# Two feed-forward parts on TensorE: block products placed between low-rank products, the low-rank output issued one token tile later, and a wait per inner tile

**Trace summary.** One profiled execution on the slowest core, in us unless ns is written; L12 is line 12 of the kernel. 1 busy time (PEld: TensorE's weight loads), 2 busy tenths in 40 slices (PEclk: granted clock), 3 DMA queues, 4 the chain that ended last, 5 costly groups with the idle time before them and its releaser, 6 DMA issues.

```text
span 2612.5 us, 50034 instructions
## 1 busy us (share of the span) xinstructions
PE 2412.5 (92%) x15564; PEld 1260.0 (48%) x15564; DVE 1913.5 (73%) x3023; ACT 1469.3 (56%) x2479; POOL 1641.6 (63%) x1312
## 2 busy tenths in 40 slices
PE   7999989997999999999999999999999999999996
PEld 3444444443554455554545554555445455555553
DVE  8666744445777778777777787787777778777777
ACT  6334422124666666666666666666666666666663
POOL 3344425556767666677666676777667677667664
PEclk9999999999999999999999999999999999999998
DMA  8000100101222222222222222222222222222233
GB/s 253 13 25 22 28 21 1 40 16 54 61 58 63 59 57 63 56 55 59 59 60 59 55 55 55 63 60 61 60 63 55 63 56 55 59 59 61 58 80 113
DMA packets 347492, 151.17 MB, mean 58 GB/s; under 512 B 296096, under 2 KB 317600, under 8 KB 346944
## 3 DMA queue, kind: packets, MB, share of 16 engines
q1 hardware_dynamic: 345344, 146.52, 22.8%
q10 hardware_dynamic: 2112, 4.19, 0.5%
HBM read 75.13 MB, written 8.40 MB: 32 GB/s over the span
## 4 chain that ended last, share of the span: by engine, by line
PE 26%; DVE 24%; issue 14%; POOL 7%; ACT 4%; DVEq 1%; POOLq 0%; ACTq 0%
PE bank L1840 17%; PE bank L1832 8%; DVE x_sb L1703 5%; DVE region L1666 4%; DVE y_sum L1726 4%; DVE region L1662 3%; DVE x_sb L1690 2%; DVE x_sb L1709 2%; DVE region L1673 2%; ACT region L1517 2%; POOL x_sb L1416 2%; POOL v_lo L1410 1%; POOL w_stage L828 1%; ACT region L1486 1%; DVE bank L1685 1%
## 5 line engine op out<-in xcount | busy, mean ns | idle before, releaser
L1840 PE MATMUL bank<-xnT_hi,w_hi 128*128 128x512 f16 x1024 | 390.3, 381 | 46.4 <-ACT region L1486 38.7
L1726 DVE TENSOR_TENSOR y_sum<-bank,y_sum 128x512 f32<-128x512 f32 x512 | 336.6, 683 | 88.6 <-PE bank L1832 88.5
L1840 PE MATMUL bank<-xnT_lo,w_hi 128*128 128x512 bf16 x1024 | 389.4, 380 | 0.0
L1840 PE MATMUL bank<-xnT_hi,w_lo 128*128 128x512 f16 x1024 | 389.4, 380 | 0.0
L1393 POOL TENSOR_TENSOR region<-region 128x512 bf16<-128x512 f32 x128 | 176.5, 1379 | 327.2 <-ACT region L1512 327.2
L1840 PE MATMUL bank<-xsum_hi,w_hi 128*128 128x512 f16 x768 | 295.1, 384 | 81.8 <-ACT region L1486 81.8
L1832 PE MATMUL bank<-ow_hi,x_sb 128*128 128x512 f16 x1024 | 351.6, 384 | 4.1 <-DVE x_sb L1720 3.5
L838 POOL TENSOR_TENSOR w_lo<-w_stage,w_hi 128x1792 bf16<-128x1792 f32 x64 | 230.0, 3594 | 118.8 <-ACT w_hi L834 118.7
L1840 PE MATMUL bank<-xsum_hi,w_lo 128*128 128x512 f16 x768 | 295.1, 384 | 0.0
L1840 PE MATMUL bank<-xsum_lo,w_hi 128*128 128x512 bf16 x768 | 295.1, 384 | 0.0
L1405 POOL TENSOR_TENSOR region<-region 128x512 bf16<-128x512 f32 x128 | 193.0, 1508 | 80.1 <-ACT region L1517 80.1
(11 more groups left out here) (258 smaller groups left out, 5858.2 us busy)
## 6 DMA issues: line engine op xcount, KB each, us to landing
w_stage<-proj_w_dram SPq DMA_DIRECT2D x128, 256.0 KB, 2.8
ow_stage<-out_w_dram SPq DMA_DIRECT2D x32, 256.5 KB, 2.7
w_stage<-w_dram SPq DMA_DIRECT2D x24, 224.0 KB, 2.6
x_spill<-x_sb SPq DMA_DIRECT2D x4, 1024.0 KB, 3.9
x_sb<-x_dram SPq DMA_DIRECT2D x3, 1024.0 KB, 11.2
region<-gate_q_dram SPq DMA_DIRECT2D x5, 512.0 KB, 10.2
region<-up_q_dram SPq DMA_DIRECT2D x5, 512.0 KB, 9.3
region<-down_q_dram SPq DMA_DIRECT2D x5, 512.0 KB, 4.4
```

The source lines that it names most:

```text
L1726: nc.vector.tensor_tensor(yt, bank[C_BANK[n % 2]][:], yt, ALU.add).then_inc(y_done, 1)
L1840: mm = nc.tensor.matmul(out[:], w, a, start=n == 0 and not onto, stop=n == len(pairs) - 1, skip_group_check=onto)
```

**Starting point.**

| | us |
|---|---|
| median of three runs | 2615.2 |
| the profiled execution | 2614.34 |
| its span | 2612.5 |
| TensorE busy | 2412.5 (92%) |
| VectorE busy | 1913.5 (73%) |
| GpSimd busy | 1641.6 (63%) |
| ScalarE busy | 1469.3 (56%) |
| layer 0, until the first matmul of layer 1's feed-forward part | 350.5 |
| layer 1's feed-forward part | 350.5 to about 600 |

**Task.**

```python
def _qlinear(x, q, scale, A, Bm):          # layer 0: a quantised matrix and a low-rank part
    w = (q.astype(jnp.float32) - Q_ZERO) * (scale * Q_STEP)[:, None]
    y = jnp.einsum('bsh,oh->bso', x, w)
    return y + LR_SCALE * (x @ A @ Bm)
g = _qlinear(x, gate_q, gate_scale, gate_A, gate_B)      # 512 -> 1376, rank 32
u = _qlinear(x, up_q, up_scale, up_A, up_B)
h = jax.nn.silu(g) * u
return _qlinear(h, down_q, down_scale, down_A, down_B)   # 1376 -> 512
...
h = jax.nn.relu(jnp.einsum('bsh,hi->bsi', hidden_states, up_w)) ** 2     # layer 1: 512 -> 1024
shared_out = jnp.einsum('bsi,ih->bsh', h, down_w)
...
return _layernorm(shared_out + routed_out, ln_gamma, ln_beta)
...
x = L0_attn_x
xn = _layernorm(x, axis=-1)
x = x + _L0_attn_ref(xn, ...) + _L0_ffn_ref(xn, ...)
xn = _layernorm(x, axis=-1)
x = x + _L1_attn_ref(xn, ...) + _L1_ffn_ref(xn, ...)
```

**Change tried.** In layer 0 the low-rank product of h and the block products become three small functions. The first token tile's block product over inner tiles 0 to 8 stands between the low-rank products of tiles 0 to 8 and those of tiles 9 and 10; its own tiles 9 and 10 come behind. The low-rank output matmul of a token tile is issued behind the block product of the next token tile. At the start of a block, the token product waits for three of the four scaled tiles of the block before, the first gate product for the fourth, and the second gate product for the low-rank addition, in place of the full sum. In layer 1 the down product of the first token tile waits for h_lo tile by tile.

```diff
--- before.py
+++ after.py
@@ -726,13 +726,15 @@
                 Ah, Al = w0["A_hi"], w0["A_lo"]
                 if first:
                     pe.wait_ge(chunk_done, A_READY)
-                wait(pe, scaled_done, TPB * j)
+                wait(pe, scaled_done, TPB * j - 1 if not first else 0)
                 split_products(bank[XA][:], [p for k in range(KT) for p in passes(
                     Ah[:, k * P:(k + 1) * P], Al[:, k * P:(k + 1) * P], xh[k], xl[k])]).then_inc(xa_done, 1)
                 for o in range(OT0):
                     rows = slice(o * P, (o + 1) * P)
-                    if o < 2:
-                        wait(pe, x_done, TPB * j)
+                    if o == 0:
+                        wait(pe, scaled_done, TPB * j)
+                    if o == 1:
+                        wait(pe, xl_done, TPB * j)
                     if first and o % 2 == 0:
                         pe.wait_ge(chunk_done, GATE_READY[o // 2])
                     wait(pe, gs_done, upto(j, o - 2))
@@ -762,26 +764,46 @@
                 if first:
                     pe.wait_ge(chunk_done, DOWN_READY)
                     pe.wait_ge(qkv_out, 2)
-                for o in range(OT0):
-                    wait(pe, h_lo_done, upto(j, o))
-                    A = slice(GU_COLS + o * R3, GU_COLS + (o + 1) * R3)
-                    for n, (w, a) in enumerate(passes(Ah[:, A], Al[:, A], h_hi[:, o, :], h_lo[:, o, :])):
-                        mm = nc.tensor.matmul(bank[HA][0:R3, :], w, a, start=(o == 0 and n == 0),
-                                              stop=(o == OT0 - 1 and n == 2))
-                mm.then_inc(xa_done, 1)
-                for i in range(TPB):
+                def down_rank(os):
+                    for o in os:
+                        wait(pe, h_lo_done, upto(j, o))
+                        A = slice(GU_COLS + o * R3, GU_COLS + (o + 1) * R3)
+                        for n, (w, a) in enumerate(passes(Ah[:, A], Al[:, A], h_hi[:, o, :], h_lo[:, o, :])):
+                            mm = nc.tensor.matmul(bank[HA][0:R3, :], w, a, start=(o == 0 and n == 0),
+                                                  stop=(o == OT0 - 1 and n == 2))
+                    if o == OT0 - 1:
+                        mm.then_inc(xa_done, 1)
+
+                def down_main(i, os):
                     ts = slice(i * P, (i + 1) * P)
-                    if i < 2:
-                        wait(pe, gs_done, upto(j, OT0 - 1))
-                    else:
-                        wait(pe, scaled_done, TPB * j + i - 1)
-                    split_products(bank[OUT_MAIN[i % 2]][:], [(a[:, o, ts], w0["down"][:, o, :]) for o in range(OT0)
-                                                              for a in (h_hi, h_lo)]).then_inc(dm_done, 1)
+                    if os[0] == 0:
+                        if i < 2:
+                            wait(pe, gs_done, upto(j, OT0 - 1))
+                        else:
+                            wait(pe, scaled_done, TPB * j + i - 1)
+                    for o in os:
+                        for n, a in enumerate((h_hi, h_lo)):
+                            mm = nc.tensor.matmul(bank[OUT_MAIN[i % 2]][:], a[:, o, ts], w0["down"][:, o, :],
+                                                  start=(o == 0 and n == 0), stop=(o == OT0 - 1 and n == 1))
+                    if os[-1] == OT0 - 1:
+                        mm.then_inc(dm_done, 1)
+
+                def down_low(i):
+                    ts = slice(i * P, (i + 1) * P)
                     wait(pe, stack_done, 3 * j + 3)
                     if i >= 2:
                         wait(pe, xl_done, TPB * j + i - 1)
                     nc.tensor.matmul(bank[OUT_LOW[i % 2]][:], stack[2][:, ts], w0["B"][0:R3, 2 * INT0P:],
                                      start=True, stop=True).then_inc(dl_done, 1)
+
+                down_rank(range(OT0 - 2))
+                down_main(0, range(OT0 - 2))
+                down_rank(range(OT0 - 2, OT0))
+                down_main(0, range(OT0 - 2, OT0))
+                for i in range(1, TPB):
+                    down_main(i, range(OT0))
+                    down_low(i - 1)
+                down_low(TPB - 1)
 
             block_of_tokens(0)
             with pe.Fori(1, NBLK) as j:
@@ -1186,11 +1208,14 @@
 
                 def down(i):
                     ts = slice(i * P, (i + 1) * P)
-                    if i == 0:
-                        wait(pe, h_lo_done, OT1 * (j + 1))
                     wait(pe, y_done, TPB * j + max(i - 1, 0))
-                    products(bank[DOWN_BANK[i % 2]][:], [p for o in range(OT1) for p in passes(
-                        h_hi[:, o, ts], h_lo[:, o, ts], *w1_tile(W1_DOWN, o, D, 0, D))]).then_inc(down_mm, 1)
+                    for o in range(OT1):
+                        if i == 0:
+                            wait(pe, h_lo_done, OT1 * j + o + 1)
+                        for n, (w, a) in enumerate(passes(h_hi[:, o, ts], h_lo[:, o, ts], *w1_tile(W1_DOWN, o, D, 0, D))):
+                            mm = nc.tensor.matmul(bank[DOWN_BANK[i % 2]][:], w, a, start=(o == 0 and n == 0),
+                                                  stop=(o == OT1 - 1 and n == 2))
+                    mm.then_inc(down_mm, 1)
 
                 fc2(0)
                 for i in range(TPB):
```

**Estimate beforehand.** TensorE was taken to set the pace in both feed-forward parts, so only its waits could be won. The terms 7.4 - 3.8 - 5.0 + 5.2 were given as about 3.5 us gained: 2611.7 us, 8 in 10 between 2606 and 2618.

**Effect.** New time over old: 0.9975, so close to no change.

The changed kernel took 2608.67 us, the median of 17 runs (2604.62 to 2613.1), beside 2615.09 us of the kernel before, also 17 runs (2613.06 to 2619.47): a ratio of 0.9975 with a 95% interval of 0.9968 to 0.9983, so 6.4 us or 0.25% faster. The profiled execution took 2608.67 us.

The account below looks back on a forecast made before the run.

Parts of the forecast that it names:

- what layer 0's waits give: Layer 0, low-rank product of the last inner tile: three waits for h_lo go, counted as 7.4 us gained.
- what three block boundaries cost: Layer 0, between blocks: first gate product waits 1.9 us for the last scaled tile; 3 to 4.3 us lost, counted 3.8.
- what layer 0's end costs: End of layer 0: VectorE's later addition shifts GpSimd's four additions, delaying the next phase's first matmul; about 5 us lost.
- what layer 1's waits give: Layer 1, down product: four waits for h_lo go; 4.5 to 6 us gained, counted 5.2, one saving possibly lost again.
- The waits for h_lo go, both of them: Both feed-forward parts: 18 block products (3.9 us) and 21 matmuls (4.5 us) put in front cover waits of 7.0 and 5.3 us.
- The attention part is untouched: Attention, the larger share of the kernel: no change of time counted.
- The way to slower: Layer 1's gains vanish into GpSimd waits, the longer gap costs clock: about 2618.5 us; slower by over 0.2% 0.13.

Follow-up runs that it names:

- layer 1's part alone: The kernel before with only layer 1's first down product waiting for h_lo tile by tile; 2612.06 us (10 runs), ratio 0.9990 to the kernel before.
- layer 0's part alone: The changed kernel with layer 1's down product as before, so only the layer 0 changes; 2613.63 us (10 runs), ratio 0.9995 to the kernel before.

**Why the prediction was right, and where its terms were off.**

The prediction was a gain of 3.5 us (2611.7 us, 8 in 10 between 2606 and 2618), with a time within 0.2% of the kernel before as the likeliest outcome. The time was 2608.67 us, inside the range, but the gain was 6.4 us, 0.25%, beyond that outcome and nearly twice the forecast. The forecast added four terms: what layer 0's waits give, what three block boundaries cost, what layer 0's end costs, and what layer 1's waits give. As written, 7.4 - 3.8 - 5.0 + 5.2, they make 3.8 and not 3.5 us. In the profiled executions they measured 7.46 - 2.04 - 4.45 + 6.86, and the attention part, put at nothing, gave back 2.2 us: 5.7 us in all. So the waits and costs that were named were where they were forecast, both costs were smaller and layer 1's gain larger, and that a slower attention part hid some of this was luck.

The main cause: TensorE sets the pace in both feed-forward parts, and the change put other products in front of its waits for h_lo, the low half of h that VectorE makes. In layer 1 four waits, 5.3 us in all, are gone from the trace, and that part became 6.86 us shorter. In layer 0 three waits, 7.0 us in all (7.46 us counted from matmul to matmul), are gone too. With the placement of the block products undone they came back as 7.0 us, and layer 1 began 10.5 us later, 1.2 us of it from the start of the kernel and 1.7 from a stretch at a lower clock. But layer 0 kept only 1.0 us of it, since the same change issues the low-rank output a token tile later. With the outputs of tiles 1 to 3 put back at once behind their own tiles, layer 1 began 8.19 us earlier than with the whole change, and the kernel took 2600.13 us (4 runs) in place of 2608.67.

- **The waits for h_lo go, both of them.** Right. The matmuls put in front (18 in layer 0, 21 in layer 1) were longer than the longest wait (2.5 and 1.3 us), and no rest of either was left.
- **The end of layer 0 pays about 5 us.** Right in kind; it measured 4.45 us. The idle time in front of layer 1's first matmul went from 4.10 to 8.55 us, because VectorE works in order: it adds up tile 2 only after a later low-rank output, the division of layer 0's small softmax stands behind that addition, and GpSimd's four additions of the result to x (4.5 us) stand behind the division. With the outputs of tiles 1 to 3 put back at once the idle time was 4.84 us.
- **Each block boundary pays 1 to 1.4 us.** Mis-sized. The wait in front of the gate product is 1.3 to 1.41 us where 1.9 was forecast, and the wait of 0.65 us (0.81 from matmul to matmul) in front of the token product is gone. What a boundary lost, read from gate product to gate product (the first from the start of the kernel), was 0.63, 0.71 and 0.70 us, 2.0 us in all where 3 to 4.3 were forecast. The forecast shifted VectorE's whole order by one tile. But the scaling of a tile needs no low-rank output and was done before it, so the addition of tile 2 started 0.53 us after its low-rank output where it had been 0.81 before, and the scaling of tile 3 started 0.14 us after the last step of the softmax division. It ended 4.46 us after the low-rank output behind the block product started, not 4.9. Layer 0's sum is 7.46 - 2.04 - 4.45 = 0.97 us, and the trace has 1.0; the forecast had -1.4.
- **Layer 1 gives 4.5 to 6 us, since one saving may go back into the wait for the rectified tile.** The discount was not needed. That wait, for VectorE to read a product out through the relu, was one of 4.83 us and is now 3.08 and 1.09 us, less in all; with layer 1's part alone it was 4.7. The four waits removed are 5.96 us from matmul to matmul. What the part gained hung on the granted clock as well, which the forecast left out here: it gained 6.86 us with the whole change, and 3.82 with layer 1's part alone, where the same four waits went and products at a lower clock took 2.7 us more.
- **The attention part is untouched.** Right for its code, wrong for its time: it took 2.2 us longer in the profiled execution. At its start the granted clock differed from run to run. With layer 1's part alone it was 0.77 over the first 15 us and 0.86 over the next 25, where the kernel before had 0.89 and 0.93; attention there was 1.9 us longer than in the kernel before. In the changed kernel's own profile those two stretches are at 0.89 and 0.93, and its 2.2 us lie at the end. At 1980 us into the part VectorE's instructions are level with the kernel before to 0.1 us; the 15 us from there are at a granted clock of 0.89 before and 0.66 after. Why the clock fell there is not shown. The kernel before and then the changed one, in the columns us, busy us of TensorE, weight load, VectorE, ScalarE, GpSimd, granted clock, DMA share, GB/s:

```profile
2579.60:2594.60 15.00, 12.47 (x86) 7.62 (x83) 10.33 (x25) 6.78 (x11) 7.29 (x6) 0.89 0.00 1
```

```profile
2571.70:2586.70 15.00, 12.77 (x76) 9.51 (x75) 8.41 (x20) 6.77 (x11) 4.09 (x4) 0.66 0.00 1
```

- **The way to slower: layer 1's gains go back into waits for GpSimd, and the longer gap at layer 0's end costs clock.** It did not come about: layer 1's gain stayed, and after the gap of 8.55 us its first 24 products took 6.84 us, as after the 4.10 us before (6.86). With layer 0's part alone the same gap was followed by 8.10 us, so in that execution a lower clock cost 1.2 us there.

The two halves alone, beside 2615.52 us of 25 runs of the kernel before: layer 1's part alone took 2612.06 us (3.5 us gained), layer 0's part alone 2613.63 (1.9 us, not to be told from none). They add up to 5.4 us, where the whole change gained 6.9 by the same median. The missing 1.5 us is within the intervals of either, some 2.5 us to each side.

**What to carry to other kernels.**

Before an operation is moved a step later to spare one engine a wait, follow what stands behind it in the order of the engine that reads it: here a matmul of 0.22 us per token tile, issued one token tile later, shifted a softmax division, four additions on another engine and the start of the next phase, and cost 8.2 us over four blocks. If only the first of a row of tiles needs the delay, delay only the first; that alone made the kernel 8.5 us faster than the change as it was. And a wait at the end of a phase counts in full (4.45 us here, beside 2.0 us at three block boundaries): look at which engine is the last to be through, not at the one that is busiest.

**What the runs showed of the hardware.**

**VectorE operations with all inputs in SBUF stood still while a GpSimd instruction ran.** In three of the four blocks of layer 0 the last h_lo took 2.40 us where its neighbours took 0.69; in the first block, where GpSimd's product started 2 us after its end, it took 0.69 too, and TensorE had no wait for it. VectorE and GpSimd in the kernel before, in order of time (start, duration):

```profile
166.26 2.40 DVE L656 TENSOR_TENSOR h_lo<-s,h_hi 128x512 bf16<-128x512 f32 x1 [0.94 <-POOL h_hi L497]
```

```profile
165.61 0.62 POOL L497 TENSOR_SCALAR h_hi<-s 128x512 f16<-128x512 f32 x1 [1.61 <-DVE s L662]
166.20 1.92 POOL L478 TENSOR_TENSOR prob<-qkv 128x1024 f32 x1
```

GpSimd's product started 0.06 us earlier and ended at 168.12; the subtraction ended at 168.66. So, as an estimate, some 1.7 us of the wait of 2.49 us that the placement hid came from this. It comes again at the start of layer 1's third block, ahead of the wait of 4.83 us for the rectified tile: one small VectorE operation took 3.43 us, where it took 0.16 and 0.17 at the next two block ends. The same two engines, same columns:

```profile
476.95 3.43 DVE L168 SCALAR_TENSOR_TENSOR y_small<-y_small,y_mv 128x4 f32<-128x4 f32 x1
```

```profile
476.77 3.59 POOL L838 TENSOR_TENSOR w_lo<-w_stage,w_hi 128x1792 bf16<-128x1792 f32 x1
```

In the changed kernel that operation took 0.16 us, and instead an addition of VectorE (x and y_sum) took 3.84 us, where its neighbours took 0.69, under the same GpSimd instruction. Two kernels show both cases for one operation: VectorE's addition of the scaled tile 1 took 0.69 us in each block of the kernel before, where GpSimd's product had ended, and 1.93 us in three blocks of four with the low-rank outputs of tiles 1 to 3 put back at once, where it started while that product ran. In that kernel, VectorE and then GpSimd:

```profile
330.28 1.93 DVE L691 TENSOR_TENSOR x_sb<-x_sb,s 128x512 f32 x1
```

```profile
329.31 2.36 POOL L484 TENSOR_TENSOR prob<-prob,qkv 128x1024 f32<-128x1024 f32 x1 [9.34 <-DVE den L672]
```

The Trainium skill's page "SBUF — State Buffer", section "Who interferes with whom", says that a VectorE instruction with two SBUF inputs contends with a GpSimd instruction that reads SBUF, and that the one that comes second is blocked for the other's whole length. All three pairs of rows here agree; no run took the GpSimd instruction away.

**The granted clock moved the time by as much as the change did.** Four executions of the kernel with the low-rank outputs of tiles 1 to 3 put back at once took 2597.53 and 2597.92 us at a mean granted clock of 0.986, and 2602.35 and 2602.64 us at 0.983. The changed kernel's 17 runs go from 2604.62 us at 0.986 to 2613.1 us at 0.982. The clock has two levels, 2.4 and 1.2 GHz, and matmuls of 512 columns start 0.216 us apart at the first and 0.43 us at the second. In layer 1 it fell behind the routing products, 48 matmuls of 8 columns each, in some blocks and not in others. TensorE in the changed kernel, in order of time, with the last of them:

```profile
475.30 0.17 PE L1164 MATMUL bank<-route_hi,xnT_lo 128*128 128x8 f16 x1
475.42 0.60 PE L1164 MATMUL bank<-xnT_hi,region 128*128 x1
476.24 1.06 PE L1164 MATMUL bank<-xnT_hi,region 128*128 x2 [0.22 <-issue]
```

The two matmuls shown together take 1.06 us, where a pair takes 0.59 at full clock. The median of the mean granted clocks was 0.986 before (25 executions) and 0.984 after (17). Side by side at the same mean clock the changed kernel is 8 to 9 us faster: at 0.984 it took 2607.81 to 2609.82 us beside 2616.26 to 2617.17, at 0.985 2605.74 to 2608.09 beside 2614.75 to 2617.08. So, as an estimate from few executions, the lower clock took some 2 us of what the change is worth. Where the clock falls was not steered in any run, so why it is lower after the change stays open.
